# Running sum of an attention stage: more products of ones on TensorE, one sum per two chunks on GpSimd

## What was changed

For tile j of a chunk, TensorE now adds `KV[:, 0..j-1]` by one product of ones each, and in the second half of a sequence one more product over the sum of the whole first half. GpSimd makes that one sum, with three additions, only where `par == 1`; two of them no longer depend on each other. Products of ones per chunk go from 3 to 6 in the first half and from 4 to 10 in the second; the four products with the triangle stay. TensorE waits for GpSimd only in the second half, for a sum made one step earlier; VectorE waits for GpSimd's sum before it writes `KV` again only where one was made.

```diff
-DVE_A, DVE_T, POOL_T, ACT_T = 84, 34, 16, 8
+DVE_A, DVE_T, POOL_T, ACT_T = 84, 34, 14, 8
...
-                if prev:
+                if prev and par == 1:
                     pool.wait_ge(s_kvd, s)
                     atleast(pool, s_cps, s - 1)
-                    if par == 1:
-                        ch.link(pool.tensor_tensor(PX[:, 1, :], KV[:, 0, :], KV[:, 1, :], ALU.add))
-                        ch.settle()
-                        ch.link(pool.tensor_tensor(PX[:, 2, :], PX[:, 1, :], KV[:, 2, :], ALU.add))
-                        ch.settle()
-                        pool.tensor_tensor(PX[:, 3, :], PX[:, 2, :], KV[:, 3, :], ALU.add).then_inc(s_px, 1)
-                    else:
-                        ch.link(pool.tensor_tensor(PX[:, 0, :], PX[:, 3, :], KV[:, 0, :], ALU.add))
-                        ch.settle()
-                        ch.link(pool.tensor_tensor(PX[:, 1, :], PX[:, 0, :], KV[:, 1, :], ALU.add))
-                        ch.settle()
-                        pool.tensor_tensor(PX[:, 2, :], PX[:, 1, :], KV[:, 2, :], ALU.add).then_inc(s_px, 1)
+                    ch.link(pool.tensor_tensor(PX[:, 0, :], KV[:, 0, :], KV[:, 1, :], ALU.add))
+                    ch.link(pool.tensor_tensor(PX[:, 1, :], KV[:, 2, :], KV[:, 3, :], ALU.add))
+                    ch.settle()
+                    pool.tensor_tensor(PX[:, 2, :], PX[:, 0, :], PX[:, 1, :], ALU.add).then_inc(s_px, 1)
...
                     pe.wait_ge(s_kvd, s)
-                    pe.wait_ge(s_px, s)
+                    if par == 0:
+                        pe.wait_ge(s_px, half)
                     atleast(pe, s_aout, s * 2 - 4)
-                    before = [None, KV[:, 0, :], PX[:, 1, :], PX[:, 2, :]] if par == 1 else [PX[:, (j + 3) % 4, :]
-                                                                                            for j in range(J)]
                     for j in range(J):
                         o = bank[:, 6 + j // 2, (j % 2) * D:(j % 2 + 1) * D]
-                        ins = pe.matmul(o, tri_f, KV[:, j, :], start=True, stop=before[j] is None)
-                        if before[j] is not None:
-                            ins = pe.matmul(o, ones_f, before[j], start=False, stop=True)
+                        sums = [KV[:, i, :] for i in range(j)] + ([PX[:, 2, :]] if par == 0 else [])
+                        ins = pe.matmul(o, tri_f, KV[:, j, :], start=True, stop=not sums)
+                        for n, v in enumerate(sums):
+                            ins = pe.matmul(o, ones_f, v, start=False, stop=n == len(sums) - 1)
                     ins.then_inc(s_cps, 1)
...
                     if prev:
-                        dve.wait_ge(s_px, s)
+                        if par == 1:
+                            dve.wait_ge(s_px, half + 1)
                         dve.wait_ge(s_pc, s)
```

## The program it belongs to

```python
fk = jnp.fft.rfft(k, axis=-1)
fk = fk / (jnp.abs(fk) + EPS)
fq = jnp.fft.rfft(q, axis=-1)
fq = fq / (jnp.abs(fq) + EPS)
fv = jnp.fft.rfft(v, axis=-1)
fkv = jnp.cumsum(fk * fv, axis=-2)
values_hat = jnp.fft.irfft(fkv * jnp.conj(fq), n=D, axis=-1)
return x + values_hat
```

## Baseline

| | before |
|---|---|
| median of 3 runs | 1816.62 us |
| profiled execution, own time | 1815.61 us |
| its span in the profile | 1813.8 us |
| PE busy, whole span | 1454.1 us (80%) |
| DVE busy | 1265.8 us (70%) |
| ACT busy | 941.2 us (52%) |
| POOL busy | 839.4 us (46%) |
| attention, 740 to 1060 us: PE, ACT, DVE, POOL busy | 259.99, 259.24, 235.52, 161.90 us of 320 |

### One profiled run, no edit

How to read it: one execution, slowest core, us unless ns; L and a number is a source line. 1 busy time by engine, 2 the same in 40 slices (tenths; PEclk the granted TensorE clock), 3 DMA queues, 4 the chain that set the end, 5 groups by cost and what they waited for, 6 DMA issues and landing times. The chain is left out here.

```text
span 1813.8 us, 34124 instructions
## 1 busy us (share of the span) xinstructions
PE 1454.1 (80%) x9654; PEld 1300.5 (72%) x9655; DVE 1265.8 (70%) x3282; ACT 941.2 (52%) x1436; POOL 839.4 (46%) x960
## 2 busy tenths in 40 slices
PE   1899999967999965788888774899999949999920
PEld 1677777757999954777777763777777739999920
DVE  4678888754777745677777644778788736777757
ACT  4333333315777735788888862333334307777710
POOL 1444444423777642455555441444444324666620
PEclk9999999987999986899999996999999979999965
DMA  8311111114555532111111001111111124555579
GB/s 288 129 49 48 48 48 55 47 65 140 164 163 164 159 122 84 32 47 46 46 46 46 1 1 41 54 49 49 52 54 48 48 78 146 161 165 162 162 246 345
DMA packets 123827, 176.73 MB, mean 97 GB/s; under 512 B 12992, under 2 KB 105040, under 8 KB 123472
## 3 DMA queue, kind: packets, MB, share of 16 engines
q1 hardware_dynamic: 89408, 95.87, 18.0%
q0 software_dynamic: 25920, 71.86, 10.7%
q10 hardware_dynamic: 8448, 8.39, 1.3%
HBM read 95.86 MB, written 86.70 MB: 101 GB/s over the span
## 5 line engine op out<-in xcount | busy, mean ns | idle before, releaser
L422 POOL DMA_INDIRECT results<-b_yb,b_goal x284 | 319.3, 1124 | 224.0 <-DVE b_yb L1139 113.5
L411 POOL DMA_INDIRECT lists<-a_rows,a_slots x256 | 259.3, 1013 | 117.6 <-issue 63.9
L482 ACT ACTIVATE a_uh<-a_gate_u 128x512 fp32r<-128x512 f32 x128 | 77.1, 624 | 245.3 <-PE bank L663 192.4
L661 PE MATMUL bank<-a_sw2h,a_uh 128*128 128x256 f32 x512 | 154.8, 302 | 44.4 <-DVE a_xtl L911 37.3
L911 DVE TENSOR_TENSOR b_htl<-b_hb,b_hth 128x512 fp32r<-128x512 f32 x142 | 99.1, 698 | 122.6 <-ACT b_hth L482 122.6
L661 PE MATMUL bank<-b_xbth,b_w1h 128*128 128x256 f32 x568 | 173.7, 306 | 3.0 <-DVE b_w1l L1130 3.0
L662 PE MATMUL bank<-b_xbtl,b_w1h 128*128 128x256 f32 x568 | 162.1, 285 | 0.0
L663 PE MATMUL bank<-b_xbth,b_w1l 128*128 128x256 f32 x568 | 162.0, 285 | 0.0
L661 PE MATMUL bank<-ew_h,b_hth 128*128 x568 | 158.6, 279 | 1.6 <-DVE b_htl L911 1.6
L662 PE MATMUL bank<-ew_l,b_hth 128*128 x568 | 157.7, 278 | 0.0
L663 PE MATMUL bank<-ew_h,b_htl 128*128 x568 | 157.6, 277 | 0.0
(11 more groups left out here) (194 smaller groups left out, 4820.3 us busy)
## 6 DMA issues: line engine op xcount, KB each, us to landing
b_xb<-lists SPq DMA_DIRECT2D x142, 264.0 KB, 2.9
t_yg<-results SPq DMA_DIRECT2D x32, 512.0 KB, 4.7
f_yf<-results SPq DMA_DIRECT2D x32, 512.0 KB, 10.8
X<-in_L_attn_x SPq DMA_DIRECT2D x16, 512.0 KB, 4.1
out<-X ACTq DMA_DIRECT2D x16, 512.0 KB, 7.2
results<-b_yb,b_goal POOLq DMA_INDIRECT x284
lists<-in_c_fill SPq DMA_DIRECT2D x16, 264.0 KB, 3.3
w_raw_ew<-in_L_ffn_ew SPq DMA_DIRECT2D x2, 2048.0 KB, 13.9
```

The source lines that it names most:

```text
L411: pool.indirect_dma_start(out=lists, out_offset=bass.IndirectOffsetOnAxis(ap=slots[:, q, k, j:j + 1], axis=0), in_=rows[:, q, j, :], in_of ...
L422: pool.indirect_dma_start(out=results, out_offset=bass.IndirectOffsetOnAxis(ap=goal[:, slot, blk:blk + 1], axis=0), in_=YB[:, slot, blk, : ...
L482: return act.activation(o, i, ACT.Copy)
L661: pe.matmul(o, a("h"), b("h"), start=first, stop=False)
```

## Forecast, written ahead of the run

ScalarE's chain was taken to bound the attention's step of about 23.5 us; the last step's +1 us on 1816.6, against up to 8 us from a fuller clock, gave 1816.5 us expected, between 1807 and 1823.

## Measured

Run time stayed within half a per cent, up by 0.14%.

| | before | after |
|---|---|---|
| median, 40 runs each | 1814.04 us (1810.41 to 1819.48) | 1816.88 us (1811.01 to 1820.16) |
| ratio | | 1.0014, 95% interval 1.0008 to 1.002 |
| profiled execution, own time | 1815.61 us | 1816.56 us |
| its span | 1813.8 us | 1814.7 us |
| PE busy | 1454.1 us | 1480.5 us |

The loss is small but outside the measurement's uncertainty: the ratio 1.0014 is 2.5 us, between 1.5 and 3.6 us by its interval (the two medians as they stand lie 2.84 us apart). A single profiled span cannot carry such a sum. The stretch behind the attention, whose code the change leaves alone, differs by 2.0 us between the two profiles (721.9 and 719.9 us to the end). So the stretches are compared one by one.

The account below looks back on a forecast made before the run.

Parts of the forecast that it names:

- the last step alone shows the longer sum, as 1.1 us: Attention's last step, with no next chunk to wait for: the cumulative sum ends 1.1 us later, +1 us on 1816.6.
- No slowdown in the headline: Whole kernel: 1816.5 us expected; chance 0.83 within 0.5%, 0.11 faster by over 0.5%, 0.06 slower.
- Steady steps in which the cumulative sum is not on the path: Second-half steps: sum ends 1.1 us later, inside TensorE's 2.75 us idle before the transposes; first half: ends where it did.
- Bound by ScalarE's chain: Attention's step of about 23.5 us: ScalarE's chain of Ln and Exp sets its length, not the cumulative sum.
- GpSimd's saved additions off the path: Attention: the additions GpSimd no longer makes are off the path; no size was given.
- A busier TensorE might keep the full clock: Transposes, 1.64 us at clock 0.93, 1.09 at 1.00: at most 0.55 us in 14 steps, 8 us, to 1809 us.
- The way to a slower time: Cumulative sum's 14 products at half speed: 12.6 us, 4.6 beyond idle time; 8 steps give 1853 us; slower had chance 0.06.

## Review

### Why the prediction was right about the steps and wrong about the end

**The main cause.** The change costs 2.5 us because in the attention's last step the cumulative sum is on the path, with nothing beside it, and fourteen products there take longer than GpSimd's three additions and eight products. From the last transposes ahead of that sum to the first load of the next weights, the kernel before took 25.09 us and the changed one 27.63 us, 2.54 us more; 40 runs of each give a ratio of 1.0014, or 2.5 us (1.5 to 3.6). With the last chunk alone put back to the old way, the changed kernel took 25.34 us for this stretch; with the last chunk alone made the new way, the kernel before took 27.78 us. This was seen in the traces only: the whole times of these two (1.0007, interval 0.9995 to 1.0019, and 1.0035, interval 1.002 to 1.0049) do not show 2.5 us by themselves, and the second holds some 4 us that the stretch does not explain. That putting the new form in and taking it out moves this stretch by 2.3 to 2.7 us is shown; that nothing else adds to or takes from the whole loss is argued from the equal size.

**The step that failed: the last step alone shows the longer sum, as 1.1 us.** The place was right, the size wrong: it measured 2.54 us. The forecast priced this term with the rows of a step in the middle of the loop, as six more products at 0.45 us, 2.7 us, less the wait of 1.54 us for GpSimd. Each part of it was different at the end:

- The six more products took 3.42 us (a sum of 8.66 us in place of 5.24). TensorE had been almost idle ahead of them, and the granted clock was 0.50 from 1070 to 1075 us, with products 0.85 us apart in place of 0.43. Kept busy up to the sum by seven products that nobody reads, TensorE ran the same fourteen in 6.25 us. So the clock costs the changed sum 2.4 us. The kernel before pays part of that too: eight products at 0.43 us would take about 3.7 us by our estimate, 1.6 less than the 5.24 measured. The difference between the two sums therefore holds 0.8 us of clock. This share moves with the moment at which the full clock comes back: the sums with eight products took 5.24, 5.49 and 5.78 us in three profiles, those with fourteen 8.45 to 8.97 in four.
- The wait at the end was 2.5 us (KV written at 1069.72, first product at 1072.23), since all three of GpSimd's additions come after KV is written. Of this only 1.17 us came back, because the products then met a second wait, for VectorE to add an older chunk's output into X out of the same PSUM banks (1.34 us from KV to the first product). With the last sum in other banks the products began 1.29 us sooner and the stretch came down to 26.18 us.
- Behind the sum another 0.29 us was lost (14.70 us in place of 14.41). The rows show where: GpSimd stood idle for 0.46 us ahead of its third operation there, where it had been 0.15 us. The same gap is in all four kernels with fourteen products in the changed loop, and not with the last chunk put back. What makes it was not tried.

Together: 3.42 - 1.17 + 0.29 = 2.54 us, against 1.1 us forecast.

**No slowdown in the headline: wrong, and the closeness of the number is luck.** The forecast's own sum said 1 us more, but it put 1816.5 us against 1816.62, because a fuller clock might give something back. The change moved the time up, not down or nowhere. That the measured 1816.88 us lies so near 1816.5 comes from the three runs of the kernel before at the start, whose median was 2.6 us above that of its 40 runs (1814.04).

**Steady steps in which the cumulative sum is not on the path: right.** TensorE's busy time in the 15 steps grew by 22 us and the steps together by 0.9 us, less than such stretches differ with the same loop. The transposes still waited for ScalarE's normalized input, 1.97 us in a step with fourteen products. With three more products still in each of these steps the time of the whole kernel did not grow (ratio 1.0000 to the kernel before). "Bound by ScalarE's chain" was only half of it: ScalarE in its turn stood idle for 3.6 to 5.5 us in each such step until TensorE had the spectrum of K.

**GpSimd's saved additions off the path: right in the steady steps only.** In the last step they were on it, and taking them away did help: the sum began 1.17 us sooner after the transposes (4.27 us in place of 5.44).

**A busier TensorE might keep the full clock and give back up to 8 us: the change did not reach it.** The forecast priced this on the transposes, at up to 0.55 us a step. The steady part had a granted clock of 0.91 before and after. With three more products in each step it rose to 0.94, and in that profile the steps were 3.2 us shorter together; that the clock did this is not shown apart from the scatter, but single steps fit it: in the changed kernel a step took 23.0 us where TensorE ran the inverse transform in 3.62 us, and 24.9 us where it took 5.65. The Trainium skill, in "TensorE: Matmul & The Clock Gate", section "Part 1: The HAM clock gate (the 'warmup' mystery)", says that the clock follows recent activity and that the point of switching is not tied to where the kernel starts. The trace agrees in that the number of products does not set the point: at the end of the attention the fifth product was the first at full pace before the change (1075.54 us), the seventh after it (1076.43 us).

**The way to a slower time, all fourteen products at half clock in every second step (1853 us): did not happen.** In the step in the middle that was read they ran at 0.43 us. Half clock met them only at the end, for the first five or so of the fourteen.

### What to carry to other kernels

Work that moves to an engine with idle time can cost nothing in the steady loop, as here, where it lay off the path, but the last iteration has to be costed by itself, from its own rows: there the same sum is on the path, and its engine may just have been idle and be at half clock. When a change takes a wait away, look for the next condition on the same instruction (here the PSUM banks that another engine still reads); it sets how much comes back. And a loop that is peeled at its end allows the old form to be kept there alone: in the trace it gave back 2.3 of the 2.5 us of the last stretch, which the whole time of that kernel is too coarse to confirm.

### What the runs showed of the hardware that had not been expected

- More work on TensorE need not make the loop longer: with three more products in each step, TensorE's busy time in the steady part went from 297.8 to 309.8 us, the granted clock from 0.91 to 0.94, and the length in the one profile of each from 354.5 to 351.3 us. The whole time was that of the kernel before (ratio 1.0000, interval 0.9986 to 1.0014).
- The length of a step goes with the clock during the inverse transform, which stands between the transposes and the next spectrum of K. Behind the first three steps of the loop, where the spectrum of K began 1.3 to 1.4 us after the low part of the normalized input, the step took 23.0 to 23.1 us; at 1.9 us, 23.7 us; at 3.0 to 3.1 us, 24.8 to 24.9 us. Three steps were of the first kind before, four in the changed kernel, and eight with three more products.
- This steady part took between 351.3 and 356.0 us in eight profiled kernels, also where its code was the same (353.6, 355.9 and 352.7 us in before and two kernels made from it). Differences of 2 us between two single profiles say nothing unless the stretch is found in which they arise.
- The products' pace moves by a factor of two with the clock: 0.85 us apart at 0.50, 0.43 us at 1.00, within one row of fourteen.
